# Two layers of attention and experts on one core: third chunk later, two-operation normalisation, and the causal layer's squares and first bf16 terms on ScalarE

## The chip, the cores and the metric

One core of a Trainium2 chip runs the whole program. The metric is the device time of one execution in microseconds (us), lower is better; the kernel before is given as the median of three runs. TensorE multiplies matrices, VectorE (DVE), ScalarE (ACT) and GpSimd (POOL) work element by element, SyncE (SP) issues the transfers. SBUF and PSUM are the on-chip memories; TensorE writes PSUM.

## The reference

Four sequences of 1024 tokens with 128 features pass through four blocks; each normalises its input, computes, normalises the result and adds it to the stream:

```python
x = x + layernorm(L0_attn(layernorm(x)))   # 16 heads of 4 on the first 64 features, softmax over 1024 keys
x = x + layernorm(L0_ffn(layernorm(x)))    # a second such attention with biases, then a mixture of 8 experts:
                                           # top 2, gelu, hidden 256; hs + 0.3 * moe_out
x = x + layernorm(L1_attn(layernorm(x)))   # causal, 16 heads of 8
x = x + layernorm(L1_ffn(layernorm(x)))    # 16 experts in 4 groups, top 4, silu(g) * u, hidden 176, and a shared one
```

The result must agree with it in float32.

## The kernel before, in words

The 4096 tokens are 8 chunks of 512 (4 tiles of 128). There are three attention layers, called 0, 1 (non-causal) and 2 (causal), and two expert layers, 0 and 1. In time they lie in four stages: attention 0 and 1 together, experts 0, causal attention, experts 1. Before each attention stage chunks pass through a chain of small steps, most of which run beside the stage in front:

- Q (4 parts, VectorE): mean and reciprocal deviation of a chunk's tokens, from `statistics` (L982). N: normalise (`normalise`, L1009, four `tensor_scalar` of 128x128 on VectorE; for layer 2 four activations on ScalarE, L692, with SHIFT = -mean x rstd, set at L1335).
- P1, P2, P3 (TensorE, through one PSUM bank for all such steps): transposes, projection to keys and queries, values. VectorE or, for layer 2 and for layer 0's first two chunks, ScalarE copies them out (`bg_to`, L671) into XT, QKF and MW.
- S (3 parts, GpSimd, `split_parts`, L598): squares of QKF (L608, for a bound on the scores, P4) and the split of QKF into three bf16 terms that together hold the float32 value: PT0 = bf16(f) (L609), f -= PT0 (L613), PT1 = bf16(f) (L614), PT2 = f - PT1 (L617). SP stores each term to HBM in a row order with all products (L541), and loads of KG and QG (L557, L560, step LD) read it back as bf16 operands with 8 terms.
- VG (GpSimd, `pad_values`, L584): the values of four heads, padded with zeros and a column of ones: memset 128x1024 (L590), memset of the ones (L592), copy (L595). There are five such buffers, taken in turn.

An attention stage goes in ticks. In each, TensorE computes scores (L806) of three (causal: two) blocks of 128 keys x 512 queries into PSUM, ScalarE takes exp of them (L665) into PR, and products with VG (L824) are summed on TensorE. GpSimd masks the diagonal blocks of the causal layer with `affine_select` (L627). Runs of products are copied out by VectorE (L1057), normalised, projected (D, E, W), and R (5 parts) normalises the attention's output Y on VectorE and adds it on GpSimd (L642).

The first expert layer goes by hidden tiles, 16 for each chunk: TensorE's up-projection (L838), gelu on ScalarE (L727), product with the token's routing weight on VectorE (L1305, 128x512, two SBUF operands), and two tiles later TensorE's down-projection (L860). The chunk's sum is copied by ScalarE (Y0, L735), transposed back (Y1; VectorE normalises the expert layer's input once more, L1012, to form the sum with 0.3 of it), normalised and added to the stream (Y2, L1328), and Y3 is the next layer's statistics. The causal layer's chains for six of the eight chunks run inside this stage.

The order of all this comes from a planner, `order` (L181): steps have predecessors with lags and a cost on VectorE and GpSimd (`spread_of`, L170), and the result, ORDER, is a list which every engine walks from first to last, doing its own part of each step. The waits between engines are semaphores (`split`, `squared`, `emptied`, `stored`, `summed`, `padded` and others).

## Time and profile before

| | us |
|---|---|
| three runs | 2161.43, 2161.89, 2163.59 (median 2161.89) |
| the profiled execution, its own time | 2163.5 |
| its span in the profile | 2160.8 |
| busy: TensorE (PE) | 1934.0, 90% |
| busy: ScalarE (ACT) | 1454.7, 67% |
| busy: VectorE (DVE) | 898.6, 42% |
| busy: GpSimd (POOL) | 531.9, 25% |
| mean granted TensorE clock | 0.984 of full speed |

The shares are means over the four stages, which have different limits: where ScalarE is full TensorE waits for it and the other way round, so the table by stage (below, first group) is read before the shares. The stages lie at 45 to 993, 993 to 1291, 1291 to 1627 and 1627 to 2161 us of the span; the 45 us ahead are the start up to the first exponential. In a timeline row, the name behind the arrow in brackets is what ended the engine's idle time, ahead of it how long that was.

### The profile page before, as it was taken

The page shows a single profiled execution, that of the slowest core. Times are in us where ns is not written, and L with a number is a line of the kernel's source. Part 1 is how long each engine was busy: PE and PEld are TensorE (multiplying, and loading weights), DVE is VectorE, ACT ScalarE, POOL GpSimd, SP SyncE. Part 2 cuts the span into 40 slices and gives each one's busy share as a digit, 9 for nine tenths or more (in the row PEclk, how much of TensorE's full clock was granted, in tenths as well). Part 3 has the DMA queues.
Part 4 walks back from the last instruction along what each step waited for, and adds up shares of the span by engine and source line. Part 5 has one row for each costly group of instructions (what it writes and reads, how often), then busy time and mean ns, then how long its engine had stood idle before and what let it go on. Part 6 is the DMA issues. An engine that isn't in the chain of part 4 may idle for free.

```text
span 2160.8 us, 30683 instructions
## 1 busy us (share of the span) xinstructions
PE 1934.0 (90%) x11228; PEld 664.7 (31%) x11228; DVE 898.6 (42%) x2748; ACT 1454.7 (67%) x1403; POOL 531.9 (25%) x590
## 2 busy tenths in 40 slices
PE   4898898898888888889989976988899999999998
PEld 1122222222212122213434432323324444444443
DVE  5144433222201010103777774466666653444433
ACT  2999999999999999996434436988982222222221
POOL 3121221111100000000041223533324444444443
PEclk9999999999999999999999988999999999999999
DMA  5221222111111011000021123422500000000000
GB/s 169 57 62 50 62 56 59 47 50 45 48 31 30 23 31 31 23 23 1 1 96 65 39 78 99 128 72 94 182 30 1 1 5 5 5 5 5 5 0 10
DMA packets 84648, 98.73 MB, mean 46 GB/s; under 512 B 8800, under 2 KB 67424, under 8 KB 83808
## 3 DMA queue, kind: packets, MB, share of 16 engines
q1 hardware_dynamic: 84448, 96.06, 15.3%
q8 instruction: 125, 2.05, 0.4%
q14 instruction: 75, 0.61, 0.1%
HBM read 60.38 MB, written 35.65 MB: 44 GB/s over the span
## 4 chain that ended last, share of the span: by engine, by line
PE 54%; ACT 20%; issue 14%; DVE 8%; DMA 1%; POOL 1%; SPq 1%; DVEq 0%; ACTq 0%; POOLq 0%
ACT PR L665 20%; PE PS L860 12%; PE PS L824 10%; PE PS L843 8%; PE PS L844 8%; PE PS L806 5%; PE PS L838 5%; PE PS L747 2%; DVE YN L1012 2%; PE PS L905 1%; DMA QG<-q_rows 1%; DVE TMP L1004 1%; DVE PR L1305 1%; PE PS L911 1%; DVE OSB L1057 1%
## 5 line engine op out<-in xcount | busy, mean ns | idle before, releaser
L665 ACT ACTIVATE PR<-PS 128x1536 f32<-128x1536 f32 (+1 forms) x972 | 1194.6, 1401 | 71.8 <-PE PS L806 70.4
L824 PE MATMUL PS<-PR,VG 128*32 128x512 f32 (+3 forms) x5632 | 705.4, 579 | 28.7 <-POOL PR L627 16.1
L806 PE MATMUL PS<-QG,KG 32*128 32x512 bf16 (+4 forms) x2816 | 373.2, 373 | 118.8 <-ACT PR L665 100.7
L729 ACT ACTIVATE PR<-PS 128x512 f32<-128x512 f32 x200 | 119.3, 597 | 392.9 <-PE PS L844 392.8
L860 PE MATMUL PS<-PR,MW 128*128 128x512 f32 x656 | 341.3, 603 | 25.0 <-DVE PR L1305 25.0
L655 POOL TENSOR_TENSOR PR<-PR,WT 128x512 f32<-128x512 f32 x176 | 226.6, 1288 | 289.9 <-DVE PR L1307 289.9
L806 PEld LDWEIGHTS PS<-QG,KG 32*128 32x128 bf16 (+1 forms) x2816 | 94.5, 92 | 652.2 <-ACT PR L665 538.1
L1307 DVE TENSOR_TENSOR PR<-PR,PS 128x512 f32<-128x512 f32 x200 | 137.4, 687 | 275.2 <-ACT PR L729 273.7
L1057 DVE COPY OSB<-PS 128x512 f32<-128x512 f32 x32 | 22.1, 691 | 449.5 <-PE PS L824 449.4
L843 PE MATMUL PS<-MT,MW 128*128 128x512 f32 x400 | 204.6, 593 | 1.7 <-DVE OSB L1057 1.1
L844 PE MATMUL PS<-MT,MW 128*128 128x512 f32 x400 | 204.2, 592 | 0.0
L727 ACT ACTIVATE PR<-PS,b 128x512 f32<-128x512 f32 x128 | 87.5, 686 | 141.9 <-PE PS L838 141.8
L824 PEld LDWEIGHTS PS<-PR,VG 128*32 128x32 f32 x5632 | 118.6, 108 | 209.3 <-issue 187.9
L860 PEld LDWEIGHTS PS<-PR,MW 128*128 128x128 f32 x656 | 125.5, 193 | 186.3 <-issue 150.8
L590 POOL MEMSET VG<- 128x1024 f32 x48 | 45.9, 955 | 555.1 <-PE PS L824 555.1
L608 POOL TENSOR_TENSOR SQ<-QKF 128x512 bf16<-128x512 f32 (+1 forms) x24 | 31.9, 1327 | 479.8 <-ACT QKF L671 373.7
L838 PE MATMUL PS<-MT,MW 128*128 128x512 f32 x256 | 135.7, 613 | 1.1 <-DVE OSB L1057 1.1
L1305 DVE TENSOR_TENSOR PR<-PR,WT 128x512 f32<-128x512 f32 x128 | 93.1, 732 | 75.1 <-ACT PR L727 72.2
L627 POOL TENSOR_SCALAR_AFFINE_SELECT PR<-PR 128x512 f32<-128x512 f32 x128 | 78.9, 638 | 181.5 <-ACT PR L665 181.4
L844 PEld LDWEIGHTS PS<-MT,MW 128*128 128x128 f32 x400 | 76.0, 190 | 95.6 <-issue 95.6
L843 PEld LDWEIGHTS PS<-MT,MW 128*128 128x128 f32 x400 | 74.8, 190 | 90.6 <-issue 89.3
L838 PEld LDWEIGHTS PS<-MT,MW 128*128 128x128 f32 x256 | 47.4, 196 | 51.7 <-issue 51.6
(140 smaller groups left out, 1244.3 us busy)
## 6 DMA issues: line engine op xcount, KB each, us to landing
KG<-k_rows SPq DMA_DIRECT2D x64, 256.0 KB, 3.2
KG<-k_rows SPq DMA_DIRECT2D x32, 512.0 KB, 3.9
QG<-q_rows SPq DMA_DIRECT2D x64, 128.0 KB, 3.5
QG<-q_rows SPq DMA_DIRECT2D x32, 256.0 KB, 4.6
q_rows<-PT SPq DMA_DIRECT2D x16, 192.0 KB, 2.8
k_rows<-PT SPq DMA_DIRECT2D x16, 192.0 KB, 2.8
q_rows<-PT SPq DMA_DIRECT2D x24, 128.0 KB, 2.5
k_rows<-PT SPq DMA_DIRECT2D x24, 128.0 KB, 2.4
```

What stands on the lines that cost most here:

```text
L655: pool.tensor_tensor(h, h, WT[:, tokens(c)], ALU.mult).then_inc(hidden[1], 1)
L665: act.activation(PR[:, at:at + n, :], PS[:, bank:bank + n, :], ACT.Exp, scale=LAYERS[a].scale).then_inc(exped, 1)
L727: act.activation(h, PS[:, i % 4, :], ACT.Gelu, bias=w["b1"][:, j:j + 1]).then_inc(act_done[0], 1)
L729: act.activation(h, PS[:, 2 * (i % 2), :], ACT.Silu).then_inc(act_done[1], 1)
L806: last = pe.matmul(PS[:, slot(e) + n, col:col + CHUNK - off], KG[k][r0:r0 + rows, h // L.hps, kt * P:(kt + 1) * P], QG[k][r0:r0 + rows, h ...
L824: last = pe.matmul(PS[32 * h:32 * h + 32, ACC, off:CHUNK], VG[:, v, kt, h, :], PR[:, (TB.at[u] + h) % RINGS[a], col:col + CHUNK - off], st ...
L838: last = pe.matmul(PS[:, i % 4, :], experts0["w1"][:, col], x_t, start=True, stop=True)
L843: pe.matmul(PS[:, bank, :], experts1["gp"][:, col], x_t, start=True, stop=True)
L844: last = pe.matmul(PS[:, bank + 1, :], experts1["up"][:, col], x_t, start=True, stop=True)
L860: pe.matmul(PS[:, acc, :], down[:, j, :], HB[:, i % HRING[m], :], start=(j == 0 and m == 1), stop=(j == NT[m] - 1)).then_inc(down_done[m], 1)
L1305: v.tensor_tensor(h, h, WT[:, tokens(c)], ALU.mult).then_inc(hidden[0], 1)
L1307: v.tensor_tensor(h, h, PS[:, 2 * (i % 2) + 1, :], ALU.mult).then_inc(gated, 1)
```

## The change

It has these parts.

1. SP: only the first two chunks' X and the four weights of the first steps are loaded ahead of the stores; X of the other chunks, 21 weights and the first expert's two matrices are issued behind the second pair of loads (LD 0 0 0 1). Chunk 2's statistics are planned behind tick 1.
2. Layer 0, first two chunks (`lead_in`): ScalarE writes the first bf16 term PT0 out of PSUM ahead of QKF; GpSimd only squares; VectorE does f -= PT0, PT1 and PT2.
3. Layer 2: ScalarE writes PT0, the square SQ (Square) and QKF out of PSUM, three activations for one; GpSimd keeps f -= PT0, PT1, PT2. ScalarE waits there for the former chunk's stores and for P4.
4. `normalise` on VectorE: two `tensor_tensor` of 128x512, with mean and rstd broadcast, in place of four `tensor_scalar` of 128x128, and a wait between the two.
5. Y1 of the first expert layer: the input is normalised by ScalarE (four activations behind Y0's copy); SHIFT is set for layer 1's statistics too.
6. Padded values of layer 2 take buffers by the position of their heads (`value_slot`), so that 11 of 16 need no memsets.
7. Waits that were met before are not repeated: ScalarE's for `summed`, TensorE's for `exped` and `padded` ahead of products.

Names in the diff: `COUNT` numbers a step among its kind, `BANK` the steps of TensorE's common bank, `TB` holds the tables of units and buffers, `CHAINS` the order of the chains.

```diff
@@ Tables, spread_of, order
+        for n, (a, b, j) in enumerate(self.values):
+            k = (b * QUADS + j) // 2
+            v = n % VSLOTS if a < 2 else 2 * (k % 3) if j % 2 == 0 else 1 + 2 * (k % 2)
+            former = [q for q in range(n) if self.value_slot[q] == v]
+            self.slot_before.append(former[-1] if former else None)
+            self.value_slot.append(v)
...
+def lead_in(a, c):
+    return a == 0 and c < 2
...
+    if kind == "S" and step[1] == 2 and step[3] == 0:
+        return 0, 0
+    if kind == "S" and lead_in(*step[1:3]):
+        return (4, 0) if step[3] else (0, 5)
...
-            add(("Q", a, c, 0), *([(("N", pa, pc), 0)] if prev else []))
+            add(("Q", a, c, 0), *([(("N", pa, pc), 0)] if prev else []), *([(("tick", 0, 1), 0)] if c == 2 else []))
...
-        if n >= VSLOTS:
-            after.append((("products", TB.value_end[n - VSLOTS]), 0))
+        if TB.slot_before[n] is not None:
+            after.append((("products", TB.value_end[TB.slot_before[n]]), 0))
@@ SP
-            for c in range(1, CHUNKS):
-                sp.dma_start(X[:, tiles(c), :], x_v[:, tiles(c), :]).then_inc(x_in[c], 16)
-                if c == 1:
-                    weights([n for n in w if n not in FIRST], w_in)
-            for name, t in experts0.items():
-                sp.dma_start(t, t_in[name]).then_inc(e_in[0], 16)
+            sp.dma_start(X[:, tiles(1), :], x_v[:, tiles(1), :]).then_inc(x_in[1], 16)
...
+                if kind == "LD" and step[1:] == (0, 0, 0, 1):
+                    for c in range(2, CHUNKS):
...
@@ GpSimd: pad_values, split_parts
+                if a < 2 or TB.values[former][0] < 2:
+                    step_done(pool.memset(VG[:, v, :, :, :], 0.0))
+                    pool.memset(VG[:, v, :, :, col + L.hd:col + L.hd + 1], 1.0)
...
+                if part == 0 and lead_in(a, c):
...
+                    pool.tensor_tensor(sq, f, f, ALU.mult).then_inc(squared, 1)
+                    return
+                if lead_in(a, c) or a == 2 and part == 0:
+                    return
...
+                    if a == 2:
+                        pool.wait_ge(emptied, BANK["P2", a, c, n - 1])
@@ ScalarE
-                if TB.units_before(e):
+                if TB.units_before(e) > (TB.units_before(e - 1) if e else 0):
                     act.wait_ge(summed, TB.units_before(e))
...
+                    act.wait_ge(filled, BANK[step])
+                    if k > 1 and n == 0:
+                        former = CHAINS[k - 2]
+                        act.wait_ge(stored[former[0]], 128 * sum(1 for q in CHAINS[0:k - 1] if q[0] == former[0]))
+                    ins = act.activation(PT[:, 0, n, :], PS[:, BG, :], ACT.Copy)
+                    if n + 1 == LAYERS[a].projections:
+                        ins.then_inc(split, 1)
+                    if a == 2:
+                        if n == 0:
+                            act.wait_ge(emptied, BANK["P4", *CHAINS[k - 2]])
+                        ins = act.activation(SQ[:, n, :], PS[:, BG, :], ACT.Square)
+                        if n == 1:
+                            ins.then_inc(squared, 1)
                     bg_to(QKF[:, n, :], PS[:, BG, :], step)
...
+                    if m == 0:
+                        act.wait_ge(shifted, SHIFTS.index((1, c)) + 1)
+                        if c:
+                            act.wait_ge(finished[0], c)
+                        for q in range(CT):
+                            t = c * CT + q
+                            last = act.activation(YN[:, q, :], X[:, t, :], ACT.Identity,
+                                                  bias=SHIFT[:, t:t + 1], scale=RSTD[0][:, t:t + 1])
+                        last.then_inc(yn_set, 1)
@@ TensorE: products
-                pe.wait_ge(exped, TB.exp_of[u] + 1)
-                pe.wait_ge(padded, 1 + max(TB.value_of[a, b, piece[0]] for piece in pieces))
+                n_values = 1 + max(TB.value_of[a, b, piece[0]] for piece in pieces)
+                if n_values > padded_seen[0]:
+                    pe.wait_ge(padded, n_values)
+                    padded_seen[0] = n_values
@@ VectorE
             def normalise(k, c, dst, src):
-                for q in range(CT):
-                    t = c * CT + q
-                    last = v.tensor_scalar(dst[:, q, :], src(q), MEAN[k][:, t:t + 1], RSTD[k][:, t:t + 1],
-                                           ALU.subtract, ALU.mult)
-                return last
+                mean, rstd = [t[:, tiles(c)].unsqueeze(2).broadcast_to([P, CT, DIM]) for t in (MEAN[k], RSTD[k])]
+                step_done(v.tensor_tensor(dst, src, mean, ALU.subtract))
+                return v.tensor_tensor(dst, dst, rstd, ALU.mult)
...
-                if kind in ("P2", "P3", "W", "L", "G") and not waited:
+                if (kind in ("W", "L", "G") or kind in ("P2", "P3") and step[1]) and not waited:
                     v.wait_ge(w_in, 16 * (len(w) - len(FIRST)))
...
+                if kind == "S" and lead_in(*step[1:3]):
...
+                        step_done(v.tensor_tensor(f, f, PT[:, 0, 0, :], ALU.subtract))
+                        v.tensor_copy(PT[:, 1, 0, :], f).then_inc(split, 1)
...
+                        v.tensor_tensor(PT[:, 2, 0, :], f, PT[:, 1, 0, :], ALU.subtract).then_inc(split, 1)
...
                     if m == 0:
-                        step_done(normalise(0, c, YN, x_tile(c)))
+                        v.wait_ge(yn_set, c + 1)
```

In SP's list at the start of the program (X, ident and blk are inputs; q_rows and k_rows the stores of the split, PT the bf16 terms) the first stores stood behind 29 others, of which some are:

```order
L523 DMA X<-in_x 128x4x128
L518 DMA identb<-in_identb 128x128
L518 DMA mask<-in_mask 128x128
...
L518 DMA gb<-in_gb 128x16
L523 DMA X<-in_x 128x4x128 x6
L527 DMA MW<-in_w 128x2048
L527 DMA MW<-in_w 128x2176
L541 DMA q_rows<-PT 64x3x512
L541 DMA k_rows<-PT 64x3x512
```

These all went out ahead of the first store. SP's list now, at the same place and at the end of the first loads, is:

```order
L536 DMA blk<-in_blk 128x32
L540 DMA X<-in_x 128x4x128
L554 DMA q_rows<-PT 64x3x512
L554 DMA k_rows<-PT 64x3x512
...
L554 DMA q_rows<-PT 64x512
L554 DMA k_rows<-PT 64x512
L570 DMA KG<-k_rows 128x1024
L573 DMA QG<-q_rows 128x512
...
L578 DMA X<-in_x 128x4x128
L536 DMA identb<-in_identb 128x128
```

The 21 weights, six chunks of X and the expert's matrices MW stand behind the loads of KG and QG for the first two quads of heads, ahead of those for the third.

In ScalarE's list in the first expert layer (PR are gelus, OT the copy Y0; XN, XT, QKF and MW are the causal layer's chain of one chunk) stood:

```order
L735 ACTIVATE OT<-PS 128x512
L727 ACTIVATE PR<-PS,b 128x512 x3
L692 ACTIVATE XN<-X,SHIFT,RSTD 128x128 x4
L727 ACTIVATE PR<-PS,b 128x512 x2
L671 ACTIVATE XT<-PS 128x512
L727 ACTIVATE PR<-PS,b 128x512 x2
L671 ACTIVATE QKF<-PS 128x512
L727 ACTIVATE PR<-PS,b 128x512 x2
L671 ACTIVATE QKF<-PS 128x512
```

There one copy stood for each half of the projection. ScalarE's list now, for the same chunk, is:

```order
L779 ACTIVATE OT<-PS 128x512
L786 ACTIVATE YN<-X,SHIFT,RSTD 128x128 x4
L771 ACTIVATE PR<-PS,b 128x512 x3
L723 ACTIVATE XN<-X,SHIFT,RSTD 128x128 x4
L771 ACTIVATE PR<-PS,b 128x512 x2
L702 ACTIVATE XT<-PS 128x512
L771 ACTIVATE PR<-PS,b 128x512 x2
L737 ACTIVATE PT<-PS 128x512
L743 ACTIVATE SQ<-PS 128x512
L702 ACTIVATE QKF<-PS 128x512
L771 ACTIVATE PR<-PS,b 128x512 x2
L737 ACTIVATE PT<-PS 128x512
```

Behind each Y0 come four activations for YN, and in place of each copy to QKF come three.

In GpSimd's list at the start of the causal stage (AFFINE_SELECT are the masks; the two splits are those of the last chunks) stood:

```order
L608 TENSOR_TENSOR SQ<-QKF 128x1024
L609 CAST PT<-QKF 128x1024
L627 AFFINE_SELECT PR<-PR 128x4x128 x4
L613 TENSOR_TENSOR QKF<-QKF,PT 128x1024
L614 CAST PT<-QKF 128x1024
L627 AFFINE_SELECT PR<-PR 128x4x128
L617 TENSOR_TENSOR PT<-QKF,PT 128x1024
L627 AFFINE_SELECT PR<-PR 128x4x128 x2
L590 MEMSET VG 128x1024
L592 MEMSET VG 128x32
L595 COPY VG<-MW 128x32x8
```

The first residual addition followed later, behind a second such memset and copy. GpSimd's list now, at the same place, is:

```order
L644 TENSOR_TENSOR QKF<-QKF,PT 128x1024
L645 CAST PT<-QKF 128x1024
L658 AFFINE_SELECT PR<-PR 128x4x128 x5
L648 TENSOR_TENSOR PT<-QKF,PT 128x1024
L658 AFFINE_SELECT PR<-PR 128x4x128
L673 TENSOR_TENSOR X<-X,Y 128x512
L658 AFFINE_SELECT PR<-PR 128x4x128 x2
L616 COPY VG<-MW 128x32x8 x2
L658 AFFINE_SELECT PR<-PR 128x4x128 x8
```

The squares and first casts are gone, the first memsets of the padded values too, and the first residual addition (X<-X,Y) stands ahead of the last two masks of its group.

## Rows read from the trace of the kernel before

**Rows 1.** Windows: span, busy PE, PEld, DVE, ACT, POOL, then clock, DMA share, GB/s.

```profile
45.00:993.00 948.00, 839.70 (x6623) 204.11 (x6621) 222.48 (x827) 923.46 (x687) 111.35 (x165) 1.00 0.17 43
...
993.00:1291.00 298.00, 270.55 (x700) 120.85 (x700) 208.49 (x558) 119.52 (x190) 59.70 (x45) 0.95 0.15 51
...
1291.00:1627.00 336.00, 287.74 (x2600) 98.45 (x2601) 196.24 (x715) 279.54 (x308) 119.03 (x178) 0.95 0.30 97
```

**Rows 2.** Chain of waits, start of the program: start, us, what.

```profile
24.11 7.55 DMA k_rows<-PT
...
38.02 2.06 DMA k_rows<-PT
```

**Rows 3.** Timeline, start of the program: start, us, operation [idle before <-releaser].

```profile
19.06 0.69 SPq L541 DMA_DIRECT2D q_rows<-PT  x1
...
25.41 0.60 ACT L671 ACTIVATE QKF<-PS 128x512 f32<-128x512 f32 x1 [2.29 <-PE PS L905]
...
31.82 1.04 POOL L608 TENSOR_TENSOR SQ<-QKF 128x512 bf16<-128x512 f32 x1 [13.24 <-DMA k_rows<-PT]
...
44.93 2.79 ACT L665 ACTIVATE PR<-PS 128x1536 f32<-128x1536 f32 x2 [16.48 <-PE PS L806]
```

**Rows 4.** Timeline, first expert layer, the first of the six stalls.

```profile
1080.17 1.90 POOL L608 TENSOR_TENSOR SQ<-QKF 128x1024 bf16<-128x1024 f32 x1 [214.85 <-ACT QKF L671]
...
1081.08 1.53 DVE L1305 TENSOR_TENSOR PR<-PR,WT 128x512 f32<-128x512 f32 x1 [0.90 <-ACT PR L727]
...
1082.53 6.56 DVE L1012 TENSOR_SCALAR YN<-YN,MEAN,RSTD 128x128 f32<-128x128 f32 x4
...
1083.59 2.13 POOL L613 TENSOR_TENSOR QKF<-QKF,PT 128x1024 f32<-128x1024 f32 x1
...
1085.78 1.04 POOL L614 CAST PT<-QKF 128x1024 bf16<-128x1024 f32 x1
...
1086.90 2.12 POOL L617 TENSOR_TENSOR PT<-QKF,PT 128x1024 bf16<-128x1024 f32 x1
...
1089.88 1.12 PE L860 MATMUL PS<-PR,MW 128*128 128x512 f32 x2 [3.58 <-DVE PR L1305]
```

**Rows 5.** Waits: who, for whom: us, times, longest.

```profile
ACT PR L727 <- PE PS L838: 141.8, 117, 8.4
...
PE PS L860 <- DVE PR L1305: 25.0, 6, 5.3
```

**Rows 6.** Lines by form: busy us, mean ns | idle before.

```profile
L1287 DVE TENSOR_TENSOR WB<-WR,T 128x512 f32<-128x512 f32 x16 | 11.0, 690 | 0.6 <-DVE T L1126 0.2
...
L1012 DVE TENSOR_SCALAR YN<-X,MEAN,RSTD 128x128 f32<-128x128 f32 x32 | 8.9, 340 | 0.0
```

**Rows 7.** Windows (as rows 1) behind three stalls of TensorE.

```profile
1091.20:1094.50 3.30, 3.30 (x6) 1.51 (x5) 1.44 (x3) 0.69 (x1) 0.00 (x0) 0.50 0.00 0
...
1285.80:1299.30 13.50, 7.95 (x36) 2.40 (x37) 9.17 (x32) 5.76 (x6) 3.29 (x4) 0.50 0.31 98
...
1395.90:1399.40 3.50, 3.50 (x36) 1.49 (x36) 0.78 (x2) 2.08 (x3) 2.08 (x4) 1.00 0.61 190
```

**Rows 8.** Timeline, causal stage, three rows at masks.

```profile
1395.88 1.06 PE L824 MATMUL PS<-PR,VG 128*32 128x512 f32 x8 [1.70 <-POOL PR L627]
...
1410.55 1.27 POOL L642 TENSOR_TENSOR X<-X,Y 128x512 f32<-128x512 f32 x1 [2.83 <-DVE Y L1012]
...
1413.14 1.94 PE L824 MATMUL PS<-PR,VG 128*32 128x256 f32 x16 [3.03 <-POOL PR L627]
```

**Rows 9.** Timeline, start of the causal stage.

```profile
1309.71 0.60 ACT L671 ACTIVATE QKF<-PS 128x512 f32<-128x512 f32 x1 [1.69 <-PE PS L905]
...
1310.21 1.94 ACT L665 ACTIVATE PR<-PS 128x1024 f32<-128x1024 f32 x2
...
1324.81 2.08 DVE L994 TENSOR_SCALAR MEAN<-TMP 128x4 f32<-128x4 f32 x1
...
1333.55 1.65 ACT L692 ACTIVATE XN<-X,SHIFT,RSTD 128x128 f32<-128x128 f32 x4 [6.74 <-DVE SHIFT L1335]
```

More of the change, by code:

```diff
@@ L352 @@
         BANK[step_] = len(BANK) + 1
+SHIFTS = [(1, s[2]) if s[0] == "Q" else (2, s[2]) for s in ORDER
+          if s[0] == "Q" and s[1] == 1 and s[3] == 3 or s[0] == "Y3" and s[3] == 3]
 _e = [s[1:] for s in ORDER if s[0] == "E"]
@@ L491, in evicts_on_act @@
         def evicts_on_act(a, c):
-            return a == 2 or (a == 0 and c < 2)
+            return a == 2 or lead_in(a, c)
         def new_quads(e):
@@ L562, in _ @@
                       .then_inc(kq_in[k], 16)
+                if kind == "LD" and step[1:] == (0, 0, 0, 1):
+                    for c in range(2, CHUNKS):
+                        sp.dma_start(X[:, tiles(c), :], x_v[:, tiles(c), :]).then_inc(x_in[c], 16)
+                        if c == 2:
+                            weights([n for n in w if n not in FIRST], w_in)
+                    for name, t in experts0.items():
+                        sp.dma_start(t, t_in[name]).then_inc(e_in[0], 16)
                 if kind == "VG" and step[1:] == TB.values[-1]:
@@ L586, in pad_values @@
                 L, n = LAYERS[a], TB.value_of[step[1:]]
[L587 to L590 removed]
+                v, former = TB.value_slot[n], TB.slot_before[n]
+                if former is not None:
+                    pool.wait_ge(summed, TB.value_end[former] + 1)
                 col, first = (j % L.pair) * L.cols, values_of(a).start + j * QH * L.hd
[L592 removed]
+                if a < 2 or TB.values[former][0] < 2:
+                    step_done(pool.memset(VG[:, v, :, :, :], 0.0))
+                    pool.memset(VG[:, v, :, :, col + L.hd:col + L.hd + 1], 1.0)
                 pool.wait_ge(emptied, max(BANK["P3", a, 2 * b], BANK["P3", a, 2 * b + 1]))
@@ L1009, in normalise, with shift @@
             def normalise(k, c, dst, src):
-                for q in range(CT):
-                    t = c * CT + q
-                    last = v.tensor_scalar(dst[:, q, :], src(q), MEAN[k][:, t:t + 1], RSTD[k][:, t:t + 1],
-                                           ALU.subtract, ALU.mult)
-                return last
+                mean, rstd = [t[:, tiles(c)].unsqueeze(2).broadcast_to([P, CT, DIM]) for t in (MEAN[k], RSTD[k])]
+                step_done(v.tensor_tensor(dst, src, mean, ALU.subtract))
+                return v.tensor_tensor(dst, dst, rstd, ALU.mult)
+            def shift(c):
+                v.scalar_tensor_tensor(SHIFT[:, tiles(c)], MEAN[0][:, tiles(c)], -1.0, RSTD[0][:, tiles(c)],
+                                       ALU.mult, ALU.mult).then_inc(shifted, 1)
             def x_tile(c):
@@ L1167, in _ @@
                     go_on(step[0:3], statistics(0, c, x_tile(c)), k == 3)
+                    if k == 3 and a == 1:
+                        shift(c)
                 if kind == "N" and step[1] != 2:
@@ L1171, in _ @@
                         v.wait_ge(emptied, BANK["P1", *CHAINS[COUNT[step] - 2]])
-                    normalise(0, c, XN, x_tile(c)).then_inc(xn_set, 1)
+                    normalise(0, c, XN[:, :, :], X[:, tiles(c), :]).then_inc(xn_set, 1)
                 if kind == "P1" and not evicts_on_act(*step[1:]):
@@ L1199, in _ @@
                     ins.then_inc(emptied, 1)
+                if kind == "S" and lead_in(*step[1:3]):
+                    _, a, c, part = step
+                    f, k = QKF[:, 0, :], COUNT[step]
+                    if part == 1:
+                        v.wait_ge(squared, k)
+                        v.wait_ge(split, 3 * k - 2)
+                        v.wait_ge(emptied, BANK["P2", a, c, 0])
+                        step_done(v.tensor_tensor(f, f, PT[:, 0, 0, :], ALU.subtract))
+                        v.tensor_copy(PT[:, 1, 0, :], f).then_inc(split, 1)
+                    if part == 2:
+                        v.wait_ge(split, 3 * k - 1)
+                        v.tensor_tensor(PT[:, 2, 0, :], f, PT[:, 1, 0, :], ALU.subtract).then_inc(split, 1)
                 if kind == "P4":
@@ L1260, in _ @@
                     else:
-                        normalise(1, c, Y, lambda q: Y[:, q, :]).then_inc(y_set, 1)
+                        normalise(1, c, Y[:, :, :], Y[:, :, :]).then_inc(y_set, 1)
                 if kind == "L":
@@ L1325, in _ @@
                     if k == 4:
-                        step_done(normalise(1, c, YN, lambda q: YN[:, q, :]))
+                        step_done(normalise(1, c, YN[:, :, :], YN[:, :, :]))
                     if k == 5:
@@ L1334, in _ @@
                     if k == 3:
-                        v.scalar_tensor_tensor(SHIFT[:, tiles(c)], MEAN[0][:, tiles(c)], -1.0, RSTD[0][:, tiles(c)],
-                                               ALU.mult, ALU.mult).then_inc(shifted, 1)
+                        shift(c)
 def host_layout(i):
```

16 lines of the change are left out of this document (8 added, 8 removed).

## Prediction

> **What bounds the kernel now.** I read the table by stages first [rows 1]. In the first attention stage ScalarE computes for 923.46 of 948 us: the exponentials set the pace there and TensorE waits for them. In the first expert layer TensorE works for 270.55 of 298 us at a granted clock of 0.95 of full; both the 27 idle us and the slow share (298 x 0.05 = 14.9 us) are to be had. In the causal stage neither is full: ScalarE 279.54 of 336, TensorE 287.74, clock 0.95 again. The profiled execution took 2163.5 us, 1.6 more than the median run; the sum is made against it and 1.6 taken off at the end.
>
> Next come the chain of waits and the timeline of the start [rows 2, 3]. The first exponential runs at 44.93. Ahead of it lies this chain: the last store of the first chunk's bf16 parts leaves at 24.11 and lands 7.55 us later; only then, at 31.82, may GpSimd begin the second chunk's split, though that chunk's projection left PSUM at 25.41 + 0.60; the split's last store leaves at 38.02, lands in 2.06, and the loads and scores follow. The first chunk's first store leaves only at 19.06, since 29 transfers that nobody needs yet stand ahead of it on SP.
>
> Third, the waits and one stall of the first expert layer [rows 4, 5]. TensorE stands six times, 25.0 us in all, up to 5.3 at a time, for VectorE's product of the hidden tile with its routing weight (L1305); the line's other waits there are ScalarE's for TensorE and cost nothing. The timeline shows why. From 1080.17 GpSimd splits a projected chunk (squares 1.90, difference 2.13, last difference 2.12). VectorE's L1305 beside the squares takes 1.53 us, where a two-input operation of that size takes 0.690, and the four normalisations of 128x128 take 6.56 in all, where one takes 0.340 in a quiet place [rows 6]. Their ends go in step with GpSimd's: operations of the two engines that read from SBUF alternate one by one. They end at 1089.09; the hidden tile is weighted only then, and TensorE stood 3.58. The clock follows: 0.50 of full right behind the stall, the lower of its two levels, 1.2 GHz, and again for 13.50 us behind the last stall [rows 7]; behind a stall of 1.70 in the causal stage it stays at 1.00 [rows 7, 8].
>
> **The change, term by term.**
>
> *Start of the program.* The first two chunks' first terms now come from ScalarE out of PSUM, GpSimd only squares, VectorE does the two differences, and SP issues the 29 transfers behind the first loads. The first chunk's stores then leave from about 15.4 instead of 19.06, the last about 8 x 0.65 us later, near 20.5, and land by 22.6 (with the 2.06 of rows 2) or 28 (with 7.55). For the second chunk the projection is out near 25.4 as before (its statistics on VectorE come behind two more operations of some 0.7 us, but lose nothing to GpSimd), the first term at about 25.8 and the last difference near 29.5: GpSimd's 1.04, VectorE's three operations of about 0.7, four hand-overs. Eight stores of 0.65 put the last at 30.75. From the last store to the first exponential it was 44.93 - 38.02 = 6.91; the same behind 30.75 gives 37.66: **-7.3 us**. If the first chunk's stores land late it is -5.5; if everything fits closer, -9. The displaced transfers take 29 x at most 0.6 = 17 us of SP's queue, to about 52; the next loads of keys stand behind them and should land near 58 to 60. They are wanted when two quads of heads are through, 64 blocks in 21 exponentials of 2.79/2 us [rows 3]: 29 us behind 37.7, near 66.
>
> *First attention stage.* The repeated waits that ScalarE and TensorE no longer make cost nothing that the trace shows: exponentials whose data is there run end to end, 2.79 us for two [rows 3], with the wait in place. 0, at best -6. Normalisation is two operations of 128x512 instead of four of 128x128: 2 x 0.690 (L1287 is such a two-input operation) = 1.38 against 4 x 0.340 = 1.36 [rows 6], but the second waits for the first's end; twice the chain to TensorE's transpose is the longer for it. **+0.7.**
>
> *First expert layer.* Six chunks are projected here. Squares and first bf16 term leave GpSimd, and ScalarE does three copies out of PSUM instead of one; GpSimd is left with the difference, a cast, and the last difference. I replay one stall with the durations of [rows 4]. Before, the weighting of the hidden tile could begin at 1089.1, about 9 us behind the projection's arrival (GpSimd's start at 1080.17 shows it). Now the input's normalisation is on ScalarE, and two normalisations of the output remain, each at worst held by one GpSimd operation. ScalarE's two more copies start GpSimd 0.98 later: 1081.15 difference to 1083.2; VectorE's L1305 then to 1083.75; cast to 1084.65; first normalisation to 1085.2; last difference to 1087.25; second normalisation to 1087.8; the waited-for L1305 begins at 1087.8, 1.3 earlier. TensorE stands about 2.2 instead of 3.6 to 4.5, and the last of the six 3.9 instead of 5.3: 5 x 2.2 + 3.9 = 14.9 against 25.0, **-10**. ScalarE's copies cost nothing themselves: a copy takes 0.60 and the next operation starts 0.50 behind its start (1309.71 to 1310.21) [rows 9], so two are 0.98; each gelu waits 141.8/117 = 1.2 us for TensorE [rows 5], and its result is used over 1.8 us later. The clock: 14.9 us are lost in the stage, some 3 of them behind the last stall; what a 2.2 us stall does lies between the stall of 1.70 without a fall and that of 3.58 with one, so half of the five's 12: **-5.9**. Bounds for the stage: 0 (as before) to -25 - 12.
>
> *Causal stage.* At its start VectorE and GpSimd hold each other again (a 128x4 operation took 2.08 at 1324.81), and ScalarE stood 6.74 us for the statistics' end before it could normalise [rows 9]. GpSimd has 3.3 us less per chunk here, so the wait should shrink by most of that, with the clock behind it: -5.5 and -2. The first exponentials stand behind ScalarE's normalisation of the expert layer's last input, 1.65 [rows 9], against less half clock: -0.5. Two chunks' added copies are on a busy ScalarE: 2 x 2 x 0.98 = +3.9. Eleven memsets of the padded values fall away; where one stood ahead of the masks, TensorE stood 1.70 [rows 8]: three places at the memset's duration and a little, -3.3. One residual addition now stands ahead of two masks instead of behind the group; such an addition (1.27) with masks behind it cost 3.03 at 1413.14 [rows 8]: between 0 and 3.0, I take +2. Two-operation normalisation with its wait, six times 0.35: +2.1. **Sum -3.3**, between -15 and +6. SHIFT's and the new `stored` wait of ScalarE come while their producers are long done (one projection has about 10 us between).
>
> *Second expert layer and end.* TensorE is full there and VectorE's and GpSimd's lists lose nothing: 0; the last chunk's normalisation lies on the path: **+0.4.**
>
> Sum: -7.3 + 0.7 - 10 - 5.9 - 3.3 + 0.4 = -25.4; 2163.5 - 25.4 = 2138.1, as a median 2136.5.
>
> **A rule against the row.** VectorE's L1305, which reads two tiles in SBUF, took 1.53 us beside GpSimd's squares [rows 4] where 0.690 is its quiet time [rows 6]; so two-input operations too are held, and the two-operation normalisation is still held, twice per chunk. The Trainium skill says in "Advanced Engine Details and Errata", VectorE Performance Modes, that the second Vector port is shared with GpSimd and that two-port Vector instructions and GpSimd's block each other. Its "SBUF — State Buffer", in the section on two separate sides, adds Vector operations with two SBUF inputs to those, against GpSimd operations that read SBUF. Row and second page agree; by the first rule alone, with normalisation and weighting free, the stage would come out as in rival B.
>
> **Rivals.**
> B, the stalls vanish: VectorE's two-input operations are not held, or GpSimd's shorter chain lets it slip through, so the other 14.9 us of stall and 5.9 of clock go too: 2136.5 - 20.8 = 2115.7. For it: GpSimd's work per chunk falls from 8.7 to 5.3 us. Against: the 1.53 of rows 4. Chance 0.17.
> C, the expert layer gains nothing: the alternation is set by the two long differences, which stay, and ScalarE hands over 0.98 later; the stalls stay at 3.6 to 5.3: 2136.5 + 15.9 = 2152.4. Chance 0.14.
> E, the start gains nothing: the landing of the first chunk's stores, not the queue, sets it (7.55 at 24.11, while the bulk moved; against: 2.06 at 38.02 in a quiet queue). 2136.5 + 7.3 = 2143.8. Chance 0.07.
> D, slower: ScalarE's added work in the expert layer, eight times 4 x 0.50 + 1.65 = 29 us, comes onto the path. It does so from the point where a gelu comes more than about 1.8 us late, and then TensorE stands for each; on top of C 2152.4 + 29 = 2181. Against: ScalarE is busy for 119.52 of 298 us there [rows 1]. Chance 0.05.
>
> **How the numbers follow.** My forecast has 0.57. Its own range, by the bounds of start and causal stage, is 2122 to 2148. The range 2113 to 2153 takes in E, most of B and half of C or more; outside are D and what of B and C lies farther. No more than about 0.2% (4.3 us) can be told from no change: D is slower, 0.05; a mixture of C, E and a causal stage at its upper bound gives the same, 0.04; all else is faster, 0.91.
>
> **What would show it.** Right: the first exponential near 37.7; six TensorE stalls at L1305 of about 2.2 in the first expert layer, and a clock there over 0.95; a causal stage 3 us shorter, ScalarE's wait for SHIFT near 3; one or two exponentials later for each pair of copies. Wrong: stalls at L860 unchanged (C) or gone (B), TensorE waiting for gelus of ScalarE (D), the second chunk's first term waiting for the first chunk's landing (E).

## The result, and the profile after

| | before | changed |
|---|---|---|
| median of 20 runs each, us | 2163.66 | 2158.18 (2153.02 to 2163.20) |
| ratio, 95% interval | | 0.9977 (0.9969 to 0.9984) |
| profiled execution, span, us | 2160.8 | 2151.3 |
| mean granted clock, profiled execution | 0.984 | 0.985 |

The kernel became 5 us faster, 0.23%; 25 were forecast. The profiled execution is the fastest of the twenty and is 9.5 us shorter than the one before; what lies between 9.5 and 5 is told with the run y0. The windows by stage answer to [rows 1]; each stage is cut at the same events as there:

```profile
37.60:986.50 948.90, 838.45 (x6627) 203.94 (x6625) 234.72 (x830) 923.57 (x687) 110.21 (x162) 1.00 0.18 47
986.50:1271.20 284.70, 265.73 (x704) 119.69 (x706) 189.12 (x517) 141.70 (x246) 42.83 (x33) 0.97 0.16 53
1271.20:1616.90 345.70, 290.14 (x2598) 97.63 (x2595) 189.53 (x679) 284.02 (x316) 103.74 (x152) 0.94 0.29 94
1616.90:2151.30 534.40, 522.57 (x1267) 234.19 (x1265) 250.82 (x528) 127.47 (x212) 230.63 (x177) 0.99 0.02 4
```

Start -7.4 (44.9 to 37.6), first attention stage +0.9, first expert layer -13.3 (298 to 284.7), causal stage **+9.7** (336 to 345.7), the rest +0.6. The forecast was -7.3, +0.7, -15.9, **-3.3**, +0.4. The causal stage is off by 13 us; the first expert layer falls 2.6 short.

The start is as worked out. ScalarE's timeline, against [rows 3]: the second chunk's first bf16 term leaves PSUM at 25.04, and the first exponential comes at 37.57.

```profile
25.04 0.60 ACT L737 ACTIVATE PT<-PS 128x512 bf16<-128x512 f32 x1 [2.28 <-PE PS L960]
...
37.57 5.48 ACT L696 ACTIVATE PR<-PS 128x1536 f32<-128x1536 f32 x4 [9.00 <-PE PS L859]
```

The first stall of the first expert layer, to be laid beside [rows 4]; L1376 is the product with the routing weight, L1066 and L1067 the two operations of the normalisation:

```profile
1074.72 2.13 POOL L644 TENSOR_TENSOR QKF<-QKF,PT 128x1024 f32<-128x1024 f32 x1 [215.80 <-ACT QKF L702]
...
1075.22 2.17 DVE L1376 TENSOR_TENSOR PR<-PR,WT 128x512 f32<-128x512 f32 x1 [1.55 <-ACT PR L771]
...
1076.91 1.38 POOL L645 CAST PT<-QKF 128x1024 bf16<-128x1024 f32 x1
...
1077.32 1.52 DVE L1066 TENSOR_TENSOR YN<-YN,MEAN 128x512 f32<-128x512 f32 x1
...
1078.37 2.45 POOL L648 TENSOR_TENSOR PT<-QKF,PT 128x1024 bf16<-128x1024 f32 x1
1078.87 2.50 DVE L1067 TENSOR_TENSOR YN<-YN,RSTD 128x512 f32<-128x512 f32 x1
1081.40 0.69 DVE L1376 TENSOR_TENSOR PR<-PR,WT 128x512 f32<-128x512 f32 x1
...
1082.15 1.13 PE L915 MATMUL PS<-PR,MW 128*128 128x512 f32 x2 [2.37 <-DVE PR L1376]
```

Three VectorE operations end 0.55 us behind three GpSimd operations; the tile TensorE wants is weighted fourth. There are five stalls of 2.36 or 2.37 and a last one of 3.57, 15.4 us; 14.9 were worked out.

The causal stage has waits that [rows 8, 9] do not lead to. First, TensorE's waits at its start and the clock right behind one; then SP's transfers near the end and TensorE's wait for a load; last, three waits that bear on other terms of the forecast (ScalarE for SHIFT, TensorE at the first masks and for a normalised chunk):

```profile
1287.17 0.60 ACT L737 ACTIVATE PT<-PS 128x512 bf16<-128x512 f32 x1 [1.68 <-issue]
1287.67 0.59 ACT L743 ACTIVATE SQ<-PS 128x512 bf16<-128x512 f32 x1
1288.14 0.60 ACT L702 ACTIVATE QKF<-PS 128x512 f32<-128x512 f32 x1
1288.62 1.96 ACT L696 ACTIVATE PR<-PS 128x1024 f32<-128x1024 f32 x2
```

```profile
1289.72 0.59 PE L859 MATMUL PS<-QG,KG 64*128 64x512 bf16 x2 [2.31 <-ACT PR L696]
...
1296.40 0.45 PE L859 MATMUL PS<-QG,KG 64*128 64x384 bf16 x4 [2.32 <-ACT PR L696]
```

```profile
1289.90:1293.10 3.20, 3.20 (x11) 0.70 (x10) 0.00 (x0) 0.68 (x1) 1.22 (x2) 0.50 0.02 5
```

```profile
1533.05 0.35 SPq L587 DMA_DIRECT2D MW<-in_gp  x1
1533.44 0.86 SPq L587 DMA_DIRECT2D MW<-in_up  x1
1534.35 0.97 SPq L587 DMA_DIRECT2D MW<-in_dp  x1
1535.41 0.41 SPq L570 DMA_DIRECT2D KG<-k_rows  x1
1535.87 0.57 SPq L573 DMA_DIRECT2D QG<-q_rows  x1
```

```profile
1551.21 1.04 PE L859 MATMUL PS<-QG,KG 64*128 64x256 bf16 x8 [8.04 <-DMA QG<-q_rows]
```

```profile
1313.35 1.65 ACT L723 ACTIVATE XN<-X,SHIFT,RSTD 128x128 f32<-128x128 f32 x4 [3.96 <-DVE SHIFT L1070]
...
1351.85 1.94 PE L879 MATMUL PS<-PR,VG 128*32 128x384 f32 x16 [2.75 <-POOL PR L658]
...
1429.20 0.66 PE L800 MATMUL PS<-ident,XN 128*128 128x128 f32 x4 [1.81 <-DVE XN L1067]
```

The three copies of one projection stand ahead of two exponentials, TensorE waits 2.31 for them and goes at 0.50 of full clock behind that. The three transfers MW are the second expert layer's weights, 1.6 MB each; the loads right behind them are the ones that TensorE waits 8.04 us for. They land 14.0 and 14.7 us behind their issue; the pair issued ahead of the weights, at 1527.33, took 3.7 and 4.3.

### The profile page after: what moved, and what is told of

The parts are those of the page before. It is cut to its first block and busy times, and to the rows that moved or that the text cites. A ratio compares the mean times of both kernels' runs of the same rounds, so it can differ in the third digit from the quotient of the medians.

```text
span 2151.3 us, 29624 instructions
## 1 busy us (share of the span) xinstructions
PE 1929.2 (90%) x11228; PEld 661.9 (31%) x11228; DVE 880.2 (41%) x2618; ACT 1482.4 (69%) x1469; POOL 496.3 (23%) x544
## 5 line engine op out<-in xcount | busy, mean ns | idle before, releaser
L879 PE MATMUL PS<-PR,VG 128*32 128x512 f32 (+3 forms) x5632 | 706.9, 580 | 20.7 <-POOL PR L658 11.4
L915 PE MATMUL PS<-PR,MW 128*128 128x512 f32 x656 | 338.5, 598 | 15.6 <-DVE PR L1376 15.6
L612 POOL MEMSET VG<- 128x1024 f32 x37 | 35.2, 951 | 526.0 <-PE PS L879 526.0
L1376 DVE TENSOR_TENSOR PR<-PR,WT 128x512 f32<-128x512 f32 x128 | 97.0, 762 | 82.0 <-ACT PR L771 79.5
L644 POOL TENSOR_TENSOR QKF<-QKF,PT 128x512 f32<-128x512 f32 (+1 forms) x22 | 33.3, 1512 | 384.3 <-ACT QKF L702 383.2
```

The lines of the kernel that those rows point to most:

```text
L879: last = pe.matmul(PS[32 * h:32 * h + 32, ACC, off:CHUNK], VG[:, v, kt, h, :], PR[:, (TB.at[u] + h) % RINGS[a], col:col + CHUNK - off], st ...
L915: pe.matmul(PS[:, acc, :], down[:, j, :], HB[:, i % HRING[m], :], start=(j == 0 and m == 1), stop=(j == NT[m] - 1)).then_inc(down_done[m], 1)
L1376: v.tensor_tensor(h, h, WT[:, tokens(c)], ALU.mult).then_inc(hidden[0], 1)
```

## The experiments

Each ratio is to the kernel before on the same chip; a difference to the changed kernel is the difference of the two ratios times 2163.7 us, with 0.9977 (0.9969 to 0.9984) for the changed kernel in the first group, 0.9972 (its second measurement, the run y0) in the second and third. The first group is x1 to x4, the second y0 to y3, the third z1 to z3. By the intervals of the two ratios each such difference is known to 3 to 5 us, so where a single edit is worth less, the trace has to show what it did.

For that the causal stage is cut at ScalarE's exponentials, of which it has 288 in every run. Between the same two of them the profiles can be compared, with the clock of each execution still in them.

**x1, the second expert layer's weights loaded later.**

```diff
                 if kind == "VG" and step[1:] == TB.values[-1]:
                     sp.wait_ge(down_done[0], CHUNKS * NT[0])
                     sp.wait_ge(padded, len(TB.values))
+                if kind == "LD" and step[1:] == (2, 3, 1, 0):
                     for name, t in experts1.items():
```

> Of the changed kernel, only the three transfers of the second expert layer's weights (4.8 MB) move on SP: from the last padded value's place to behind the loads for the last sequence's second half, first quad pair; SP's waits stay where they are. Theory 1 (the weights, now issued 2.4 us ahead of a load of keys and queries instead of 5 us, make TensorE's 8.04 us wait for QG in the causal stage): that wait falls under 1 us, the half clock behind it goes, 5 to 8 us faster than the changed kernel, about 2152 median. Rival (SP stands too long at its wait for the padded values and issues the load late): the wait stays within 1 us of 8.04. Second rival: the weights now come late and TensorE waits at the start of the second expert layer, over 1 us there.

0.9945 (0.9932 to 0.9957), 6.9 us faster than the changed kernel. TensorE's wait for QG is gone and the second expert layer starts as promptly as before; a wait for masks comes in its place, which had stood hidden behind it, and half clock follows this one (0.50 from 1555 to 1559), so the part of the expectation on the half clock fell:

```profile
1555.78 1.51 PE L880 MATMUL PS<-PR,VG 128*32 128x256 f32 x12 [3.55 <-POOL PR L659]
```

Theory 1 holds: SP's waits were left where they are, so it was the bulk ahead of the loads. From the 201st to the 251st exponential, where the wait lay, this profile takes 56.1 us against 61.1 and 60.5 in the two of the changed kernel and 55.5 in the one before.

**x2, the last two chunks' squares and first term on GpSimd again.**

```diff
-                if lead_in(a, c) or a == 2 and part == 0:
+                if lead_in(a, c) or a == 2 and c < 6 and part == 0:
                     return
...
+                    if not (a == 2 and c >= 6):
                         ins = act.activation(PT[:, 0, n, :], PS[:, BG, :], ACT.Copy)
...
-                    if a == 2:
+                    if a == 2 and c < 6:
                         if n == 0:
```

> Of the changed kernel, the causal layer's last two chunks (whose projection runs inside the causal stage) get squares and first bf16 term from GpSimd again, one ScalarE copy instead of three; chunks 0 to 5 keep the change; the order of steps stays. Theory 1 (ScalarE and TensorE go hand over hand at the start of that stage, so each pair of added copies, 0.98, is paid in full, and the 2.3 us waits of TensorE that it makes drop the clock): from the stage's first exponential to the 31st 6 to 9 us less for the copies, some 3 us more for SHIFT coming later, net 3 to 6 us faster than the changed kernel. Rival (the copies lie beside TensorE's work and only the planner's order costs): within 1 us of the changed kernel in that stretch; or slower by 3 through SHIFT.

0.9958 (0.9945 to 0.9970), 4.1 us faster. TensorE's waits of 2.31 and 2.32 are 1.36 each:

```profile
1293.95 0.39 PE L860 MATMUL PS<-QG,KG 64*128 64x512 bf16 x2 [1.36 <-ACT PR L696]
...
1298.07 0.40 PE L860 MATMUL PS<-QG,KG 64*128 64x384 bf16 x4 [1.36 <-ACT PR L696]
```

From the stage's first exponential to the 31st this profile is 2.6 us shorter than the changed kernel's first and 4.9 shorter than its second, where 3 to 6 were expected; the second, like this one, has half clock ahead of the copies and the first has not. The half of the expectation on SHIFT fell: ScalarE's wait for it is 4.14 against 3.96, not 3 us more.

**x3, the first residual addition held back.**

```diff
+            if step == ("R", 2, 0, 4) and ("tick", 1, 737) not in at:
+                n += 1
+                continue
             late = any(length and t > now + 5 for length, t in zip(apart, free))
```

> Of the changed kernel, only the first chunk's residual addition of the causal layer is held back to the tick where the kernel before had it (behind the masks of its group), and what hangs on it follows later. Theory 1 (GpSimd's 1.27 us addition ahead of two masks makes TensorE's 2.75 us wait at the masks and the half clock behind it): that wait goes under 1 us, 2.5 to 4.5 us faster. Rival (the wait moves to the next group, as in the kernel before where it was 3.03): one wait of 2 to 3 us there in its place, within 1 us of the changed kernel.

0.9957 (0.9942 to 0.9972), 4.3 us faster. The wait of 2.75 at the first masks is gone; the next one, at the second chunk's addition, is 3.00 as it was 3.06. Theory 1 holds. By the intervals its size is anything from 1 to 8, but the place is clear: from the 41st to the 61st exponential this profile takes 19.1 us, both of the changed kernel 23.5.

**x4, four operations for every normalisation on VectorE.** The old body of `normalise` stands again, everything else stays.

```diff
-                step_done(v.tensor_tensor(dst, src, mean, ALU.subtract))
-                return v.tensor_tensor(dst, dst, rstd, ALU.mult)
+                for q in range(CT):
+                    t = c * CT + q
+                    last = v.tensor_scalar(dst[:, q, :], src[:, q, :], MEAN[k][:, t:t + 1], RSTD[k][:, t:t + 1],
+                                           ALU.subtract, ALU.mult)
+                return last
```

> Of the changed kernel, only VectorE's normalisation goes back to four operations of 128x128 per chunk. Theory 1 (VectorE's and GpSimd's SBUF operations alternate one by one, so two operations instead of four save one or two GpSimd operations per projected chunk of the first expert layer): TensorE's five stalls there go from 2.37 to 3.5 or more, with the clock behind them; 6 to 12 us slower in that stage, 2 to 3 us faster in the causal stage by 0.6 per chunk, 4 to 9 us slower in all. Rival (the stalls are set by GpSimd's two differences alone): stalls stay at 2.4 and the kernel is 2 to 4 us faster.

0.9933 (0.9921 to 0.9946), **9.5 us faster**, where I expected it slower. The waits group of TensorE for the weighted tile is 16.7 us in seven against 15.6 in the changed kernel, so here my theory of the two-operation form fell; the stalls are no longer alike, from 2.09 to 3.87:

```profile
PE PS L915 <- DVE PR L1378: 16.7, 7, 3.9
PE PS L800 <- DVE XN L1067: 16.4, 7, 9.4
```

What it costs is in the second of these groups: TensorE's transposes (L800) wait for the normalised chunk 20.0 us in the changed kernel and 16.4 here; the three of the causal stage are 1.81 each there and 1.01 to 1.16 here. Two of these three lie between the 61st and the 201st exponential: there the three variants of the changed kernel with four operations at these places (x4, y3, z1) take 145.3 to 146.8 us, its own two profiles and those of the six variants with two 149.0 to 153.6.

**y0, the changed kernel once more**, with a second profile.

> The changed kernel itself, as a measure on the same chip for the three runs beside it and a second profile. Theory 2 (TensorE's stalls are the same in every execution, but which of the stalls near 2 us drop the clock is not, and the median is above the first profile for that reason): the stalls of the first expert layer are again 2.37 to 0.02, with other ones of them followed by half clock than 1156.7 and 1228.3; the median is 4 to 6 us under the kernel before. Rival (the first profile's execution did other work faster): stalls differ by more than 0.1.

0.9972 (0.9960 to 0.9984), 6.1 us faster than the kernel before. The profiled execution has a span of 2161.0, 9.7 us over the first, and the stalls are the same to 0.02. The clock is not. Windows right behind the first stall of the first expert layer (stall 2.37 in both), of the first profile and then of this one:

```profile
1082.30:1085.70 3.40, 3.40 (x9) 1.29 (x10) 2.50 (x5) 0.69 (x1) 0.00 (x0) 1.00 0.08 28
```

```profile
1082.90:1086.20 3.30, 3.30 (x5) 1.05 (x6) 2.47 (x4) 0.00 (x0) 0.00 (x0) 0.50 0.11 38
```

And behind the wait of 1.81 for a normalised chunk at 1433.86, in this profile, and the causal stage as a whole:

```profile
1434.40:1437.80 3.40, 3.40 (x26) 0.86 (x24) 1.00 (x2) 2.14 (x3) 0.34 (x2) 0.50 0.01 3
...
1273.50:1626.60 353.10, 298.12 (x2598) 99.08 (x2595) 189.43 (x679) 284.48 (x316) 103.17 (x152) 0.92 0.28 93
```

Theory 2 holds: the same waits drop the clock in one execution and not in the next. The causal stage took 353.1 here and 345.7 in the first profile; the twenty runs go from 2153 us at a mean clock of 0.985 to 2163 at 0.980.

**y1, all squares and first terms of the causal layer on GpSimd again** (the conditions of x2 without the chunk's number).

> Of the changed kernel, all chunks of the causal layer get squares and first bf16 term from GpSimd again (one ScalarE copy instead of three); the order of steps and all else stay. Theory 1 (GpSimd's shorter split is what shortened the expert layer's stalls): the five stalls of 2.37 go to 3.4 or more, the last of 3.57 to 4.5 or more, 6 to 14 us slower in that stage, 1 to 5 us faster at the start of the causal stage as in the run with the last two chunks. Rival (the stalls shortened because the expert layer's input is normalised by ScalarE): stalls stay within 0.3 of 2.37.

0.9945 (0.9930 to 0.9959), 5.9 us faster. In the expert layer, where I expected it 6 to 14 slower, it is not: 279.0 us from the first tile to the causal stage against 282.1 and 283.7. It is not shown to be faster there either, since x2, whose six chunks run there as in the changed kernel, took 279.0 too, with one stall followed by half clock as here. The timeline, to be laid beside the stall of the changed kernel above:

```profile
1073.25 1.90 POOL L637 TENSOR_TENSOR SQ<-QKF 128x1024 bf16<-128x1024 f32 x1 [214.75 <-ACT QKF L702]
...
1077.16 2.50 DVE L1068 TENSOR_TENSOR YN<-YN,RSTD 128x512 f32<-128x512 f32 x1
...
1079.69 1.41 DVE L1377 TENSOR_TENSOR PR<-PR,WT 128x512 f32<-128x512 f32 x1
...
1081.15 1.12 PE L916 MATMUL PS<-PR,MW 128*128 128x512 f32 x2 [1.80 <-DVE PR L1377]
```

GpSimd begins 1.0 us earlier (1.47 by these two timelines, of which 0.43 is the whole program's lead there), since it does not wait for the two more copies, and the operation that the weighting has to sit out is a short cast instead of a long difference: the stall is 1.80. The addition behind it is held as well, and behind three of the stalls a second, shorter one of 0.75 follows, so that the whole group is 14.8 us against 15.6.

**y2, the expert layer's input normalised by VectorE again** (the four activations and their wait taken out, two operations at the old place).

> Of the changed kernel, VectorE normalises the expert layer's input again (two operations), ScalarE no more. Theory 1 (these operations never met a GpSimd operation, 0.340 each in the kernel before, and so cost nothing): the six stalls stay within 0.3 of 2.37 and 3.57, the causal stage's first exponential comes 1 to 1.7 us earlier behind the last down-projection, the rest within 1 us; 0 to 2 us faster than the changed kernel. Rival (VectorE's time was the bound): stalls grow by 0.7 or more each, 4 us or more slower.

0.9975 (0.9966 to 0.9985), the same as the changed kernel; all six stalls are the same, 2.37 and 3.57. Theory 1 holds: this part is worth nothing that can be measured.

**y3, the four edits of x1 to x4 together.**

> The changed kernel with four edits together: weights of the second expert layer loaded later, last two chunks' split on GpSimd, first residual addition held back, four normalising operations of 128x128. Theory (their effects lie in different places and add up but for the clock): by the single runs against the changed kernel -6.9, -4.1, -4.3 and -9.5 us, 24.8 at most; I expect 12 to 20 us faster than the changed kernel, 2138 to 2147, with TensorE's wait for QG, the 2.3 us waits at the stage's start and the 2.4 us wait at the first masks gone. Rival (they share the same half-clock times, so that only the largest counts): 8 to 11 us faster, near the run with four operations alone.

0.9878 (0.9862 to 0.9894), median 2137.85, 20 us faster than the changed kernel. The single effects add up to 24.8, and most of it is there: the causal stage takes 325.0 us from its first to its last exponential, 339.1 and 346.4 in the changed kernel, 329.0 in the kernel before.

**z1, the four edits, y1's in place of x2's, and the two-operation form for the first expert layer's output alone.**

> The changed kernel with: all squares and first terms of the causal layer on GpSimd, two-operation normalisation only for the first expert layer's output (four operations elsewhere), the second expert layer's weights loaded later, first residual addition held back. Theory 3 (the two-operation form gains only where VectorE and GpSimd alternate and costs where TensorE waits for it; ScalarE's copies cost both at the causal stage's start and, by starting GpSimd 1.5 us later, in the expert layer): first expert layer's stalls about 1.8 with half clock behind at most one of five, that stage 279 or less, causal stage 328 to 331, in all 3 to 7 us faster than the run with four edits, 2131 to 2135. Rival (copies on ScalarE do pay in the expert layer once normalisation is short): stalls of 2.4 or more, no faster than 2137.

0.9860 (0.9839 to 0.9881), median 2134.1 against 2163.8: the fastest of all, though by the intervals not told apart from the run with four edits. Its windows for the first expert layer and the causal stage show the clock at 1.00 in the one, and 14.5 us less than the changed kernel's first profile in the other:

```profile
986.70:1267.50 280.80, 261.50 (x708) 117.57 (x708) 200.50 (x517) 131.46 (x222) 64.69 (x45) 1.00 0.16 54
1267.50:1598.70 331.20, 287.55 (x2592) 97.35 (x2593) 189.80 (x707) 280.16 (x308) 107.97 (x156) 0.96 0.30 99
```

**z2, the kernel before with one part of the change alone**, the two-operation form (`normalise_two`) for the first expert layer's output.

```diff
-                        step_done(normalise(1, c, YN, lambda q: YN[:, q, :]))
+                        step_done(normalise(1, c, YN, lambda q: YN[:, q, :]) if m else
+                                  normalise_two(1, c, YN[:, :, :], YN[:, :, :]))
```

> The kernel before with one part of the change alone and in one place: two operations instead of four for the normalisation of the first expert layer's output. Theory 3: the five stalls go from 3.6 to 4.5 to about 1.8, the last from 5.3 to about 3.5, at most two of them drop the clock; that stage 295.4 to 278 to 283, 12 to 18 us faster than the kernel before, other stages within 1 us. Rival (the change's shorter stalls need ScalarE's part): stalls stay over 3, less than 4 us faster.

0.9922 (0.9905 to 0.9939), 17 us faster than the kernel before, over three times what the whole change brought. The group of [rows 5] is

```profile
PE PS L860 <- DVE PR L1310: 14.7, 9, 3.5
```

instead of 25.0 in six (the six take 12.4 now, three shorter ones come beside them), and the stage, 298 us before, is

```profile
992.70:1272.70 280.00, 262.65 (x700) 117.94 (x700) 206.63 (x544) 119.49 (x190) 64.70 (x45) 0.99 0.16 53
```

**z3, the five buffers of padded values in turn again, with all memsets.**

> Of the changed kernel, the padded values take the five buffers in turn again, with all memsets; all else stays, but the planner dates the last padded value, and with it SP's loads of the second expert layer's weights, one load of keys earlier, as in the kernel before. Theory (the dates of the new buffers made the wait for QG): TensorE's 8 us wait at about 1551 is gone though no transfer was edited, memsets ahead of masks cost 3 to 4 us again; 1 to 5 us faster than the changed kernel. Rival (the bulk collides wherever it stands): a wait for QG of over 3 us remains, and the memsets make it 0 to 4 slower.

0.9957 (0.9942 to 0.9972); the 3.2 us to the changed kernel are within the noise, so by its time this run decides nothing. The trace does: SP issues the weights one load earlier, and the wait of 8 us is gone though no transfer was edited: the new buffers' dates had moved the step that carries them. TensorE's waits for masks are 15.7 us in all, 11.4 in the changed kernel.

## Why the prediction failed

The steps in their order:

*Start, first attention stage, end:* right, -7.4, +0.9 and +0.6 for -7.3, +0.7 and +0.4. Rival E did not come: the second chunk's first term left PSUM as soon as it was there.

*First expert layer, "-10" and "-5.9":* close (stalls -9.6, stage -13.3 and in y0 -11.7, for -15.9). The replay of a stall is met operation by operation: the second normalisation ends 6.65 us behind GpSimd's first operation in both. What the prediction did not see is that GpSimd's shorter list and the shorter normalisation do the same thing. Alone, the normalisation brings 25.0 us of stall to 14.7 (z2), ScalarE's part with four operations to 16.7 (x4), both to 15.6. By these timelines each takes away operations that alternate; a second helper finds none left on the path, and brings a handover 1.0 us later, as worked out. The rows of the stall show the holding: L1376 took 2.17, of which 1.6 is the rest of L644's 2.13, and 0.69 once GpSimd had nothing left to do. The exclusive use that the Trainium skill describes in "SBUF — State Buffer", in the section on two separate sides (whoever starts first has the pair for its whole instruction), agrees with these rows. Rival B fell, since stalls of 2.37 remained. With it fell what the note on VectorE Performance Modes in "Advanced Engine Details and Errata" of the Trainium skill gives when it is taken alone. C fell with the shorter stalls, and of D nothing is seen: TensorE's waits have none for a gelu.

*Causal stage, "Sum -3.3":* this step failed, and most of the miss lies in it: +9.7 in the first profile, +17.1 in the second. Cut at exponentials and against the kernel before, the first profile is 2.1 us longer up to the 41st, where the terms for SHIFT, the first exponentials and the copies forecast -4.1; 3.4 longer in the next 20, at the residual addition (+2 forecast); 1.7 shorter in the next 140; 5.6 longer in the next 50, at the wait for QG (nothing forecast); and 0.6 longer in the rest. The second is 4.5, 3.4, 2.8, 5.0 and 1.7 longer. By terms:
- Not in the sum at all: the 8.04 us wait for QG. The prediction says of padded values only that "eleven memsets fall away". It did not ask what else hangs on the moved step, though SP issues 4.8 MB of weights at the last padded value. x1 and z3 each remove the wait; by x1's time it is worth 6.9.
- "-5.5 and -2" for SHIFT: ScalarE's wait went from 6.74 to 3.96 only, -2.8, and the half clock behind it from 10.2 us to 6.8, worth some 1.7: -4.5 for -7.5. The wait ends with VectorE's chain of small operations, of which GpSimd's remaining difference still holds one (2.08 before as after).
- "2 x 2 x 0.98 = +3.9" for the copies: each pair does lengthen a wait of TensorE by about that, from 1.34 to 2.31 and 2.32 in the seventh chunk, from some 0.35 to 1.32 and 1.33 in the eighth. Not in the term is the half clock that follows the two longer ones. Undoing the pairs gave back 4.1 by time (x2).
- "+2" for the residual addition: 2.75 us of wait and half clock behind it, 4.3 by x3.
- "+2.1" for two-operation normalisation: priced as 0.35 each. The chain to TensorE is 0.65 to 0.8 longer, and a wait of 1.81 drops the clock in some executions where 1.0 to 1.2 did not; with all other stages 9.5 us by x4.
- "-3.3" for the memsets: about -4 (TensorE's waits for masks, z3 against the changed kernel), right.

*The clock.* Half of five stalls, as the prediction took it, is a fair mean: of the seven profiles with these five stalls, five show it behind two of them, one behind one and y0's behind four. It was not applied to the new waits near 2 us that the change makes in the causal stage. The first profile is one of the two executions with the highest mean clock, 0.985; the median, 5 us over it, is at 0.983.

What stays open: which of equal waits drops the clock; how far the parts' effects, each known to 3 to 5 us, overlap; and what parts 1, 2 and 7 are worth each, since none of them was run alone: the start's 7.4 us stand in the trace for the first two together.

## What to carry to other kernels

Where two engines alternate on SBUF, an operation's own length says little: find the operation that a third engine waits for, see how many pairs stand ahead of it and how long each partner is, and take out the fewest that free it. The two-operation form in one place did more here than the seven parts of the change together. When a plan is made from dates, look after each edit at what every queue carries at the moved steps, transfers above all. A wait of TensorE near 2 us can cost more than itself, so work on an engine that goes hand over hand with TensorE is priced by the wait it makes, and a form of an operation is chosen place by place.

## What the runs showed of the hardware

Equal waits did not give equal clocks: behind a stall of 2.37 us the granted clock was 1.00 in one execution and 0.50 in another of the same program, and behind a wait of 1.81 it was 0.50 in y0's. In two profiles (x2 and x4) even the first attention stage had a stretch at half clock, behind two waits of TensorE of 0.95 and 0.84 us that stand in the changed kernel's first profile too (0.95 and 0.85), without it. In x2's it is:

```profile
401.30:408.00 6.70, 6.50 (x32) 0.98 (x36) 0.69 (x1) 4.53 (x4) 1.31 (x3) 0.50 0.17 45
```

The second surprise is that VectorE's operations under this alternation take about their partner's time whatever their own work: 0.69 became 1.5 beside a cast or squares and 2.2 to 2.5 beside a difference, and one of 128x4, which takes 0.17 us otherwise (L1049 at 1272.84 of the changed kernel), took 2.08 beside a difference of 2.14.
